# Key-row copies of pair 0 started part by part, and the swapped mask's transfers held back, in a two-block perceiver kernel

## The edit

Copies of pair 0 are issued in the order of the parts: those of the high part once it is complete, then those of the middle part, then that of the low part. The other pairs keep their copies, in the same order of parts, with no wait of their own. GpSimd, which issues the two transfers of the swapped mask, first waits until all rows of pairs 0 and 1 have landed.

```diff
-            sp.wait_ge(st("k_split"), 8)
             for hp in range(PAIRS0):
-                for i, (kp, _) in enumerate(TERMS):
-                    for j in range(2):
-                        r = 64 * j + TERM_ROWS[i]
-                        h = 16 * hp + HD0 * j
-                        sp.dma_start(K6[r:r + HD0, hp, :, :].rearrange("p b k -> p (b k)"),
-                                     kparts[h:h + HD0, kp, :]).then_inc(st(k6_sem(hp)), 16)
+                for part, ready in enumerate(("k_hi", "k_mid", "k_split")):
+                    if hp == 0:
+                        sp.wait_ge(st(ready), 8)
+                    for i, (kp, _) in enumerate(TERMS):
+                        for j in range(2):
+                            r = 64 * j + TERM_ROWS[i]
+                            h = 16 * hp + HD0 * j
+                            if kp == part:
+                                sp.dma_start(K6[r:r + HD0, hp, :, :].rearrange("p b k -> p (b k)"),
+                                             kparts[h:h + HD0, kp, :]).then_inc(st(k6_sem(hp)), 16)
             keys_split(sp)
...
             reached(pool, "mt_ready")
+            for hp in range(2):
+                pool.wait_ge(st(k6_sem(hp)), 2 * 16 * len(TERMS))
             for j in range(2):
                 pool.dma_start(MTs[64 * j:64 * j + 64].rearrange("p c q -> p (c q)"),
                                MT[64 - 64 * j:128 - 64 * j].rearrange("p c q -> p (c q)")).then_inc(L["ms"], 16)
```

## What the kernel has to compute

```python
def _L0_xattn_ref(query, key, value, Wq, bq, Wk, bk, Wv, bv, Wo, bo, mask):
    H, D = (16, 8)
    ...
    scores = jnp.einsum('bhqd,bhkd->bhqk', q, k) / math.sqrt(D)
    neg_inf = jnp.asarray(jnp.finfo(scores.dtype).min, scores.dtype)
    scores = jnp.where(mask, scores, neg_inf)
    attention = jax.nn.softmax(scores, axis=-1)
    out = jnp.einsum('bhqk,bhkd->bhqd', attention, v)
    out = out.transpose(0, 2, 1, 3).reshape(Bt, St, E)
    return out @ Wo.T + bo
...
x = x + _L0_xattn_ref(_layernorm(x, axis=-1), ctx_1024, ctx_1024, ..., mask_1x1xSxS2_bk0)
x = x + _L0_attn_ref(...)
x = x + _L0_ffn_ref(...)
x = x + _L1_xattn_ref(...)
x = x + _L1_attn_ref(...)
x = x + _L1_ffn_ref(...)
```

## The kernel as it stood

| | us |
|---|---|
| median of 3 runs (lowest, highest) | 577.31 (577.23, 580.96) |
| profiled execution, its own time / span | 579.9 / 577.9 |
| busy: TensorE / VectorE / ScalarE / GpSimd | 514.2 / 353.8 / 313.3 / 136.3 |
| first key-row copy issued | 23.18 |
| swapped mask's two transfers issued | 28.4 and 29.1 |
| first unit of the first pass starts | 41.47 |
| the next five units start | 43.40, 45.95, 48.36, 49.74, 51.12 |
| first unit of the second pass starts | 58.73 |
| last unit of the second pass starts its scores | 166.4 |

### Profiler output for the unedited kernel

The page is one execution under the profiler, slowest core; times in us unless marked ns, Lnnn a source line. Parts: engine busy times, 40 slices in busy tenths (PEclk is TensorE's granted clock), DMA queues, the critical chain, the costliest instruction groups (busy, mean ns, idle before and its releaser), DMA issues. The chain is left out here.

```text
span 577.9 us, 11581 instructions
## 1 busy us (share of the span) xinstructions
PE 514.2 (89%) x4574; PEld 316.0 (55%) x4574; DVE 353.8 (61%) x885; ACT 313.3 (54%) x604; POOL 136.3 (24%) x128
## 2 busy tenths in 40 slices
PE   5969888999899999979799789999996999878897
PEld 2632344444454678666455336576552657535697
DVE  4737787888326468876667875545766554573411
ACT  4744887777737434440565664454883545053542
POOL 3400660000005013281455600003771000010000
PEclk9998999999898999998899999999999999999899
DMA  8464445300000000000000000000000000250000
GB/s 306 102 126 100 100 96 177 124 3 2 2 3 0 1 1 2 0 2 1 0 1 1 0 1 2 1 2 1 0 1 1 1 2 2 101 245 1 1 2 9
DMA packets 4370, 21.97 MB, mean 38 GB/s; under 512 B 1087, under 2 KB 1607, under 8 KB 3287
## 3 DMA queue, kind: packets, MB, share of 16 engines
q1 hardware_dynamic: 4156, 20.72, 12.1%
q0 software_dynamic: 160, 0.52, 0.5%
HBM read 14.29 MB, written 0.13 MB: 25 GB/s over the span
## 5 line engine op out<-in xcount | busy, mean ns | idle before, releaser
L1661 DVE CUSTOM_DVE_ANT_0 mask<-PS,maskq 128x512 bf16<-128x512 f32 x128 | 83.1, 688 | 27.7 <-PE PS L1011 24.0
L705 ACT ACTIVATE mask<-PS 128x512 f32<-128x512 f32 x128 | 74.5, 596 | 20.4 <-PE PS L1051 15.8
L596 POOL TENSOR_TENSOR tiny<-tiny,halves 128x8 f32<-128x8 f32 x34 | 55.6, 1636 | 94.5 <-DVE tiny L1817 94.4
L1940 DVE CUSTOM_DVE_ANT_0 R<-PS,mask 128x512 f32<-128x512 f32 (+1 forms) x60 | 33.8, 608 | 29.0 <-PE PS L1332 28.8
L1332 PE MATMUL PS<-R 64*128 64x512 f32 (+1 forms) x160 | 39.0, 571 | 4.4 <-DVE tiny L1940 4.2
L1067 PE MATMUL PS<-mask,R 128*9 128x128 f32 x1024 | 41.5, 278 | 0.0
L777 ACT ACTIVATE R<-PS 128x512 f32<-128x512 f32 x34 | 20.3, 597 | 36.3 <-PE PS L1249 34.6
L929 PE MATMUL PS<-c 128*128 128x512 bf16 x152 | 37.7, 393 | 1.8 <-ACT R L886 0.9
L1359 PE MATMUL PS<-R 128*64 128x128 f32 x544 | 38.5, 280 | 0.1
L1359 PEld LDWEIGHTS PS<-R 128*64 128x64 f32 x544 | 28.9, 136 | 17.3 <-ACT R L829 7.9
L833 ACT ACTIVATE R<-R,tiny 128x2176 f32<-128x2176 f32 x12 | 25.2, 2102 | 23.6 <-DVE tiny L1947 23.6
(11 more groups left out here) (329 smaller groups left out, 991.7 us busy)
## 6 DMA issues: line engine op xcount, KB each, us to landing
R<-R SPq DMA_DIRECT2D x96, 64.0 KB
R<-in_w_dram SPq DMA_DIRECT2D x1, 4608.0 KB, 13.8
w<-in_w_dram SPq DMA_DIRECT2D x1, 2989.5 KB, 12.3
w_ctx<-in_ctxT_dram SPq DMA_DIRECT2D x4, 512.0 KB, 6.4
rows<-in_rows_dram SPq DMA_DIRECT2D x1, 996.0 KB, 12.3
c<-in_c_dram SPq DMA_DIRECT2D x1, 647.5 KB, 9.2
w<-in_c_dram SPq DMA_DIRECT2D x1, 576.0 KB, 9.5
R<-R POOLq DMA_DIRECT2D x2, 256.0 KB, 9.7
```

The costliest lines, as they stand in the source:

```text
L596: pool.tensor_tensor(rnk1[:, n % 2, :], ssk1[:, n % 2, :], halves[:, 0:8], ALU.pow).then_inc(st("krn"), 1)
L705: act.activation(PT0[:, i % 3, :], PS[:, P2_BANKS[i % 3], :], ACT.Exp).then_inc(st("exp0"), 1)
L1661: v.tensor_tensor_reduce(junk[:, i % 2, :], PS[:, P1_BANKS[i % 3], :], maskq[:, c * 512:(c + 1) * 512], 1.0, LOWEST, ALU.add, ALU.max, mx0 ...
L1940: v.tensor_tensor_reduce(SC[m % 6][:, k * 512:k * 512 + n], PS[:, 2 * (u % 2) + j, 0:n], mask1[:, pair // PAIRS1, k * 512:k * 512 + n], 1. ...
```

## Measured

The kernel now needs 0.72% less time.

Over 21 timed executions the changed kernel took 574.08 us (570.99 to 580.38); the kernel before took 577.31 us in its first three and 578.98 us in the 21 that stand beside these. One execution of the changed kernel, the one of 580.38 us, was in a slower state and is left out of the ratio. The ratio of the two kernels is 0.9928, with a 95% interval of 0.9908 to 0.9948: 0.72% faster, about 4.2 us of 577.3 (the medians of the 21 lie 4.9 us apart). The profiled execution took 573.94 us, with a span of 571.8 us, 6.1 us shorter than the span before.

A forecast was written before the change was run, and what follows sets the result against it. It took TensorE's wait for pair 0's key rows as the bound where the change acts: 4.7 us for the wait plus 2.7 for the clock, less 3.2 given back, left about 4.2; forecast 572.8 us, range 569.8 to 576.6.

The forecast's parts named there:

- 4.7 us for the wait: At TensorE's wait for pair 0's key rows: first scores start near 36.8 instead of 41.47, 4.7 us gained.
- A late start and a competitor add up: At pair 0's row copies: beginning only at 23.18 and the mask's two transfers in flight both delay first scores, waiting 4.74 us.
- First scores near 36.8, without idle time: At TensorE's first scores: rows land before its earlier work ends, so scores start near 36.8 instead of 41.47.
- The clock: Score steps up to the group's maximum: without the idle stretch and its 0.50 clock they shrink by about 2.7 us.
- The mask's arrival: Before the transposed scores: mask issued about 40.5, second transfer lands at 53.3, scores start about 54.5; 3.2 us given back.
- The stages behind shift as a whole: Stages behind the transposed scores: they should shift as a whole, with about 4.2 us of gain left.

The follow-up runs named there:

- the second look: The kernel before, unchanged, profiled once more on another chip than the four variants; span 577.1 us, with a wait of 3.51 us for pair 0's rows.

## Looking back

### Why the prediction was right, and where a step missed

The time of 574.08 us lies in the range of 569.8 to 576.6 that was given, a change within 1% was called the likeliest, and a gain of 0.72% (95% interval of the ratio 0.9908 to 0.9948) was measured. The mechanism held in the main, but two of the steps were mis-sized, and that the total came so close is partly luck. The sum itself is off by a little: 4.7 us for the wait, 2.7 for the clock and 3.2 given back leave 4.2, which off the median of 577.31 makes 573.1, where 572.8 was forecast.

**The main cause: the mask's transfers no longer compete with the first row copies.** Before, TensorE waited 4.74 us for the first head pair's key rows, which twelve 64 KB copies bring, while two 256 KB transfers of the swapped mask, needed only later, were in flight beside them. With the mask held back alone, and the copies started as late as before, the kernel took 573.64 us, a ratio of 0.9917 (0.9883 to 0.9951), no worse than with both parts. With the copies started early alone the ratio was 0.997 (0.9931 to 1.0009), and TensorE still waited 2.03 us for the rows. From 29 to 37 us the row queue moved 0.41 MB before, 0.91 MB after, and 0.87 MB with the mask held back and the copies begun late. With the copies put behind the mask instead, the mask landed in 4.0 and 4.4 us rather than 7.4 and 12.1, so neither set is slow by itself. The Trainium skill, page "DMA: Bandwidth & Descriptors", section "Issuing engines are not separate DMA queues", says that transfers started by the scalar, sync or gpsimd engine all end up on the same 16 DMA engines and interleave. The traces agree in this: the rows (0.41 against 0.87 MB) and the mask (12.1 against 4.4 us) each went slower with the other in flight, though different engines issued them.

**"A late start and a competitor add up": half right.** The prediction took the late start of the copies as a delay of its own. Beside the mask it counts in the traces: with the copies alone begun early the wait was 2.03 us, in two looks at the kernel before 4.74 and 3.51. But it is hidden once the competitor is gone: with a start at 23.68 the rows came 0.49 us after TensorE was ready (37.72), with a start at 21.12 they came in time (36.97). TensorE's earlier work, which ends near 37 in either, is the floor. No timed difference between the mask held alone and both parts together stands clear of the noise.

**First scores near 36.8, without idle time: right.** They started at 36.97.

**The clock: right in the trace.** After the wait of 4.74 us the granted clock was 0.50 (1.2 GHz) through 42 to 48 us, and the nine score units up to the group's maximum took 14.2 us (41.47 to 55.65); after the change the clock stayed at 1.00 and they took 11.2 us (36.97 to 48.20), 3.0 us less against 2.7 forecast. Against the second profile of the unchanged kernel, where they took 12.6 us, it is 1.4 us less. With fillers put over the wait in the kernel before, and the copies and the mask issued when they were, the first scores started as late (41.22), the clock stayed at 1.00, and the units took 11.2 us too. So the idle stretch, not the transfers as such, brought the clock down. That run's time was not clear of noise (0.9981, 0.9952 to 1.001).

**The mask's arrival: mis-sized.** The prediction reused its landing times of before (12.1 us for the later transfer), had it arrive at 53.3 and gave 3.2 us of the gain back. It was issued at 42.60 and 43.4, later than the 40.5 assumed, but landed 4.9 and 7.0 us after, and TensorE waited 0.84 us. From the group's maximum to the transposed scores it took 3.6 us instead of 3.1, so 0.5 us was given back and not 3.2; the transposed scores started at 51.82, not 54.5. The old durations were themselves stretched by the contention with the row copies; alone, both transfers took some 4 us. Why the later row copies stretched them less than the first ones did was not tried.

**The baseline: the trace shown was a long one.** In the traces the transposed scores moved forward by 6.9 us and the span shrank by 6.1 us, more than the 4.2 us of the times. A second profile of the unchanged kernel had a wait of 3.51 us instead of 4.74 and its transposed scores at 55.84 instead of 58.73; against that one the gain in front is 4.0 us, close to what was timed. That profile was taken on another chip than the variants, and two profiles do not tell which wait is the usual one. As far as they show, the total came out close by luck, because two misses, one in each direction, cancelled: too much given back for the mask (by 2.7 us), and a starting point 2.9 us later than another execution of the same kernel had.

**The stages behind shift as a whole: right within their own spread.** From the start of the transposed scores to the end it was 519.2 and 521.3 us in two profiles of before, 520.0 after, and 517.4 to 519.1 in the four variants, a spread of 3.9 us that follows no part of the change. It is as large as the gain, so a single span does not rank the variants; the rankings above rest on the timed ratios and, within the front, on the waits.

### What to carry to other kernels

When two sets of transfers are in flight together, ask which consumer comes first and hold the other set back by a semaphore; here that was worth 0.8% alone, while starting the urgent set 2 us earlier was worth 0.3% alone, not clear of the noise, and nothing that could be timed on top of the other. A landing time read from a contended stretch is no property of the transfer: size it again for the load it will meet. And a wait of several microseconds in one trace should be looked at in a second one before it is priced, together with the granted clock behind it.

### What the runs showed of the hardware

The same two 256 KB transfers inside SBUF landed in 4.0 and 4.4 us alone, in 4.9 and 7.0 us beside the later row copies (4.6 and 5.7 in the run with only the mask held back), and beside the first ones in 7.4 and 12.1 us, 6.2 and 11.3 in the second look, 6.1 and 11.0 with the fillers and 5.0 and 9.9 with the copies begun early. With row copies alone in flight the DMA share was near one half (0.50 from 30 to 34 us in the changed kernel, at 102 GB/s), and with the mask beside them it was 0.91 at 115 GB/s in the same stretch before: nearly twice the busy time for an eighth more bytes. It is not always so: with the copies begun early and the mask beside them the same stretch shows 0.73 at 169 GB/s. What makes the difference was not tried.

```profile
30.00:34.00 4.00, 4.00 (x26) 2.80 (x24) 2.71 (x6) 2.44 (x6) 0.00 (x0) 1.00 0.91 115
```

```profile
30.00:34.00 4.00, 4.00 (x28) 2.82 (x26) 2.92 (x6) 2.47 (x5) 0.00 (x0) 1.00 0.50 102
```

The Trainium skill, page "DMA: Bandwidth & Descriptors", section "Why a DMA increments its semaphore by 16 and not by 1", says that a transfer's slowest dimension decides how many of the 16 engines it uses; for a row copy, of 8 partitions, that would be 8 of them. This is an estimate from the page; a share of one half agrees with it, but does not show which engines were busy.

The queue that issues the row copies was held up as well. One issue took 0.62 us as a rule; in the kernel before, one of the first twelve took 1.86 us while the mask was in flight, and with the mask ahead of the rows none did:

```profile
L486 SPq DMA_DIRECT2D R<-R x12: 624/625/1858, 23.2 to 31.9; - x12
```

```profile
L487 SPq DMA_DIRECT2D R<-R x12: 624/625/742, 33.5 to 41.0; - x12
```

TensorE's granted clock fell in or behind idle stretches of 3.51, 4.74 and 8.04 us and did not behind one of 2.03 us, each seen in one profile.
